# Ternary rounding in two GpSimd steps with the clamp on VectorE, all low halves on VectorE, and the loads of w1 and w2 behind the packs

### What does this kernel compute?

```python
# x: (64, 64, 256), ctx: (64, 64, 256), both f32
x = x + tanh(g_xattn[0]) * channel_attention(layernorm(x), ctx, ctx)   # 8 heads of 8 batch-local rows, softmax over 256 columns
x = x + tanh(g_ffn[0])   * bit_ffn(layernorm(x), w1, w2)               # w1 (1024, 256), w2 (256, 1024)
x = x + tanh(g_xattn[1]) * decayed_summary_layernorm(layernorm(x), ctx)
x = x + tanh(g_ffn[1])   * lora_experts(layernorm(x), Wg, W1, W2, W3, A1, B1, A2, B2, A3, B3)  # top 2 of 8

def weight_quant(w):                       # inside bit_ffn, for w1 and w2
    scale = 1.0 / clip(mean(abs(w)), 1e-5, None)
    return clip(round(w * scale), -1.0, 1.0) / scale
```

### What was edited?

The rounding of a ternary matrix on GpSimd becomes two steps without minimum and maximum; VectorE then clamps the rounded bf16 matrix, for w1 between two maxima late in attention, for w2 behind the turned xq. The low halves of W1 and W3 move from GpSimd to VectorE, between those of A and B. The loads of w1 and w2 move from ScalarE's queue to SyncE's, w1 behind the packs of tile 1 and w2 behind those of tile 2; the stores of the parts of tiles 1 and 2 are interleaved with tile 1's packs. ScalarE copies the first maxima before it sums w1, and sums w2 after the 16th exponential.

```diff
-LOW_POOL, LOW_DVE = ("W1", "W3"), ("A1", "A3", "B1", "B3", "W2", "A2", "B2")
+LOW_DVE = ("A1", "A3", "W1", "W3", "B1", "B3", "W2", "A2", "B2")
...
-            store_parts(0)
+            store_parts(0, 1)
+            store_parts(0, 0)
             load_pack(sp, 0, range(0, 3))
             sp.dma_start(ident[:, :], t["ident_dram"]).then_inc(sem("ident_in"), 16)
-            store_parts(1)
-            load_pack(sp, 1, range(6))
+            store_parts(1, 1)
+            store_parts(2, 1)
+            store_parts(1, 0)
+            load_pack(sp, 1, range(3))
+            store_parts(2, 0)
+            load_pack(sp, 1, range(3, 6))
             load_values(0)
-            store_parts(2)
+            load("w1")
             load_pack(sp, 2, range(6))
-            store_parts(3)
+            for k in (1, 0):
+                store_parts(3, k)
             load_values(1)
+            load("w2")
             load_pack(sp, 3, range(6))
...
             t["high_half"](pool, "W3")
             copy_values(3)
-            t["low_half"](pool, nc.gpsimd, "W1")
-            t["low_half"](pool, nc.gpsimd, "W3")
...
             load_pack(act, 0, range(3, 6))
-            for n in ("w1", "w2"):
-                act.dma_start(t["nat"][n][:, :, :], t[n + "_dram"]).then_inc(prep("in_" + n), 16)
             normalize(2)
             kvs_turned()
             normalize(3)
+            copy_maxima(0)
             absolute_sum(0)
-            copy_maxima(0)
-            absolute_sum(1)
...
+                    if i == 15:
+                        absolute_sum(1)
...
-            nc.gpsimd.tensor_scalar(w, w, tmp[:, 8 + j:9 + j], 1.0, ALU.mult, ALU.min).then_inc(prep("clamped"), 1)
-            pool.wait_ge(prep("clamped"), 2 * j + 1)
-            nc.gpsimd.tensor_scalar(w, w, -1.0, ROUND, ALU.max, ALU.add).then_inc(prep("clamped"), 1)
-            pool.wait_ge(prep("clamped"), 2 * j + 2)
-            nc.gpsimd.tensor_scalar(out, w, -ROUND, 1.0, ALU.add, ALU.mult).then_inc(prep("ternary"), 1)
+            nc.gpsimd.tensor_scalar(w, w, tmp[:, 8 + j:9 + j], ROUND, ALU.mult, ALU.add).then_inc(prep("rounded"), 1)
+            pool.wait_ge(prep("rounded"), 2 * j + 1)
+            nc.gpsimd.tensor_scalar(out, w, -ROUND, 1.0, ALU.add, ALU.mult).then_inc(prep("rounded"), 1)
...
+            def ternary_clamped(j):
+                out = t[("w1T", "w2T")[j]]
+                dve.wait_ge(prep("rounded"), 2 * j + 2)
+                V.tensor_scalar(out, out, 1.0, -1.0, ALU.min, ALU.max).then_inc(prep("ternary"), 1)
...
                 x_turned(0)
-                for n in ("A1", "A3", "B1", "B3"):
+                ternary_clamped(1)
+                for n in LOW_DVE[:6]:
                     low_half(n)
                 hidden_scaled(0, 0)
...
                 if n in (18, 26):
                     inverse_mean((n - 18) // 8)
+                if n == 24:
+                    ternary_clamped(0)
```

More of the change, by code:

```diff
@@ L224, in load_values, with store_parts @@
                 sp.dma_start(v_in[:, 2 * j:2 * j + 2, :], t["values_dram"][j]).then_inc(sem(f"v_in{j}"), 16)
[L227 to L231, removed]
+            def store_parts(T, k):
+                parts_ready(sp, k, T)
+                sp.dma_start(parts_dram[T, 3 * k:3 * k + 3].rearrange("t r l -> r t l"), parts[:, T, 3 * k:3 * k + 3, :]
+                             ).then_inc(sem(f"parts_out{T}"), 16)
             def load_ones():
@@ L799, in low_half @@
                 eng.wait_ge(prep("high_act"), HIGH_ACT.index(n) + 1)
-            ops.tensor_tensor(t[n + "_lo"], nat[n][:, :, :], t[n + "_hi"], ALU.subtract).then_inc(prep("low_pool" if n in LOW_POOL else "low_dve"), 1)
+            ops.tensor_tensor(t[n + "_lo"], nat[n][:, :, :], t[n + "_hi"], ALU.subtract).then_inc(prep("low_dve"), 1)
         def high_half(pool, n):
@@ L1482, in low_ready @@
             def low_ready(*names):
-                for order, done in ((LOW_POOL, "low_pool"), (LOW_DVE, "low_dve")):
-                    last = max((order.index(n) + 1 for n in names if n in order), default=0)
-                    at_least(pe, prep(done), last)
+                pe.wait_ge(prep("low_dve"), max(LOW_DVE.index(n) + 1 for n in names))
             PARTS = ((0, 0), (1, 0), (0, 1))
```

### What did one profiled run look like?

How to read it: one execution, slowest core, us unless ns; L and a number is a source line. 1 busy time by engine, 2 the same in 40 slices (tenths; PEclk the granted TensorE clock), 3 DMA queues, 4 the chain that set the end, 5 groups by cost and what they waited for, 6 DMA issues and landing times. The chain is left out here.

```text
span 267.8 us, 4270 instructions; the slowest of 8 cores (264.0 to 267.8 us)
## 1 busy us (share of the span) xinstructions
PE 188.4 (70%) x1560; PEld 125.9 (47%) x1562; DVE 179.5 (67%) x391; ACT 98.5 (37%) x200; POOL 125.4 (47%) x149
## 2 busy tenths in 40 slices
PE   0065057688689845881039878989859599999995
PEld 0051013233242312450036456977747458888884
DVE  5779268694478887979974718878966536345651
ACT  7212046584445751900602662334213041242400
POOL 4568250299999986031521006945621101655500
PEclk9999999995789985786555799999997759999999
DMA  5399456799910200000000000000000010000001
GB/s 144 99 206 285 121 176 185 183 275 310 354 62 5 70 19 2 0 0 0 1 0 0 2 0 0 4 0 2 1 2 0 0 39 2 0 2 1 4 0 40
DMA packets 9635, 17.39 MB, mean 65 GB/s; under 512 B 1725, under 2 KB 6142, under 8 KB 9358
## 3 DMA queue, kind: packets, MB, share of 16 engines
q1 hardware_dynamic: 8910, 14.57, 18.9%
q10 hardware_dynamic: 704, 2.56, 3.9%
HBM read 14.89 MB, written 2.16 MB: 64 GB/s over the span
## 5 line engine op out<-in xcount | busy, mean ns | idle before, releaser
L493 DVE TENSOR_REDUCE neg_max<-bank 128x4 f32<-128x1024 f32 x32 | 37.7, 1219 | 19.3 <-PE bank L518 19.2
L434 ACT ACTIVATE probs<-bank 128x512 f32<-128x512 f32 x64 | 35.1, 598 | 25.9 <-PE bank L518 24.9
L518 PE MATMUL bank<-pack 64*128 64x256 bf16 x256 | 28.0, 336 | 21.5 <-DMA pack<-parts_scratch 10.0
L1494 PE MATMUL bank<-first,halves 128*128 128x256 bf16 x336 | 39.4, 273 | 1.6 <-ACT first L960 1.6
L1494 PEld LDWEIGHTS bank<-first,halves 128*128 128x128 bf16 x336 | 33.0, 98 | 5.8 <-issue 1.8
L1494 PE MATMUL bank<-early,halves 128*128 128x256 bf16 x216 | 33.2, 314 | 2.3 <-DVE first L1126 2.3
L859 POOL TENSOR_TENSOR first<-first,early 128x256 f32<-128x256 f32 x14 | 11.9, 850 | 43.2 <-DVE first L1126 28.5
L518 PEld LDWEIGHTS bank<-pack 64*128 64x128 bf16 x256 | 10.9, 106 | 43.4 <-DMA pack<-parts_scratch 10.5
L1126 DVE TENSOR_TENSOR first<-first,bank 128x256 f32<-128x256 f32 x28 | 11.6, 417 | 25.5 <-ACT first L960 17.4
L1494 PEld LDWEIGHTS bank<-early,halves 128*128 128x128 bf16 x216 | 22.8, 112 | 10.3 <-DVE first L1126 4.1
L582 PE MATMUL bank<-probs,values 128*32 128x256 f32 x256 | 23.6, 447 | 1.5 <-ACT rest_of L407 1.3
(11 more groups left out here) (207 smaller groups left out, 325.4 us busy)
## 6 DMA issues: line engine op xcount, KB each, us to landing
pack<-parts_scratch SPq DMA_DIRECT2D x21, 128.0 KB, 3.1
first<-in_L_ffn_w_dram ACTq DMA_DIRECT2D x2, 1024.0 KB, 10.4
first<-in_L_ffn_W_dram SPq DMA_DIRECT2D x2, 896.0 KB, 10.4
spare<-in_L_ffn_B_dram SPq DMA_DIRECT2D x2, 896.0 KB, 15.8
parts_scratch<-early SPq DMA_DIRECT2D x8, 192.0 KB, 3.6
rows<-in_rows_dram SPq DMA_DIRECT2D x4, 256.0 KB, 4.9
pack<-in_L_ffn_W_dram SPq DMA_DIRECT2D x1, 896.0 KB, 17.9
pack<-in_L_ffn_A_dram SPq DMA_DIRECT2D x1, 896.0 KB, 9.8
```

The costliest lines, as they stand in the source:

```text
L434: nc.scalar.activation(probs[:, i % PROBS, :, :].rearrange("p a q -> p (a q)"), s2[:, place_of_head[i] % 3, :], ACT.Exp, scale=SCALE).then ...
L493: nc.vector.tensor_reduce(neg_max[:, T % 2, :, h, :, 0], s1[:, 2 * (n % 2):2 * (n % 2) + 2, :].rearrange("p b (m l) -> p b m l", m=2), AX. ...
L518: return nc.tensor.matmul(out, pack[rows, T, side, h, k * P:(k + 1) * P], pack[rows, T, 1 - side, h, :], start=True, stop=True)
L1494: last = mm(out, lhs[a], rhs[b], start=start and i == k == 0, stop=stop and 3 * i + k == n - 1, skip_group_check=True)
```

### What were the times without the change?

| | us |
|---|---|
| median of 3 runs | 268.66 (268.2 to 273.01) |
| profiled execution, its own time | 269.49 |
| its span, slowest core | 267.8 (cores: 264.0 to 267.8) |
| TensorE matmul busy | 188.4 (70%) |
| VectorE (DVE) busy | 179.5 (67%) |
| ScalarE (ACT) busy | 98.5 (37%) |
| GpSimd (POOL) busy | 125.4 (47%) |

### Did it help?

Change in run time: +2.8%.

The changed kernel takes 276.11 us (median; 275.34 to 277.4), the kernel before 269.51 us in the same runs. The ratio is 1.0277, with a 95% interval of 1.0192 to 1.0363: slower by 2.8%, or 7.4 us; the interval reaches from just under 2% to 3.6%. The ratio is taken over the fast executions alone, so it gives more than the 6.6 us by which the two medians differ.

A forecast was written before the change was run, and what follows sets the result against it. One chain was taken to set the end: packs feed score matmuls, attention feeds the first bit-linear layer on VectorE, experts follow. 268.7 - 3.3 (front) - 2.3 (bit-linear layer) = 263.1 us; predicted 263, range 258 to 268.

The forecast's parts named there:

- the second of those below: Front, tile 1's maxima: weights arriving earlier delay them by about 1 us more, cutting a 4.3 us gain to 3.3.
- the fifth: Attention to first bit-linear layer: 5.29 us wait for xq goes, VectorE gains 4.8 and saves 1.8; net gain 2.3 us.
- the packs of tile 1 come early: Front: pack 1 is issued from about 21.5 us instead of 27.45, and PE goes on near 28.5 instead of 34.85.
- The exponentials start near 34.8 us instead of 39.1: Front, ScalarE: w1 lands near 32.5 us, its sum takes 1.91, then exponentials start; 4.3 us sooner.
- The sum of w2 falls into a wait between tiles: Attention, ScalarE: the moved sum of w2 falls into a wait between tiles; 1.91 us for a sum.
- 1.4 + 4.0: VectorE behind xqT: A1 and A3 need some 1.4 us instead of 3.23; low halves of W1 and W3 add 4.0.
- GpSimd's rounding in two steps becomes quick: GpSimd, per matrix: two slow steps, 7.09 us for one of them, become one quick one.
- The way to slower that the prediction named: Maxima of tiles 1 and 2: some 4 us more each, VectorE's 4.8 us not hidden; about 272 us, chance 0.04.

The follow-up runs named there:

- the engine part alone: The kernel before with only the two-step rounding, the clamp and all low halves on VectorE, queues and sums unchanged: 271.16 us, ratio 1.0088.

### Why was the prediction wrong?

Forecast were 263 us and a gain of 5.6 us; the change cost 7.4 us. One step, the second of those below, turned the sign; another, the fifth, was wrong by a smaller amount.

1. *Without w1 and w2 beside them the packs of tile 1 come early, and TensorE goes on near 28.5 us instead of 34.85.* Right: 29.35 us, where it had stood 8.59 us for the pack and now stood 2.87.

2. *Weights that arrive earlier should delay the maxima of tile 1 by about 1 us more.* This is the step that failed, and it is the main cause of the measured outcome. The maxima of each tile travel as a 16 KB load from ScalarE's queue, and the first exponential of the tile can't be computed before it lands. Moving w1 and w2 to SyncE's queue, in among the packs, and with the earlier packs all later weights forward, put megabytes of weights ahead of it. TensorE waited 5.36 us for tile 0's maxima and 9.56 us for tile 1's, 14.9 us in total against 3.4 us before on the slowest core; tile 1's load took 13.0 us, and 4.4 us in the kernel before, though both issued it at 48.7 us. With the new queue order alone the kernel took 275.0 us, 2.0% more than before. Over the eight cores these waits add up to 10.8 to 14.9 us, and to 3.4 to 6.2 us before. With the weights held back until each maxima load had landed, and the sum of w1 moved, the changed kernel took 264.97 us, 1.1% less than before, and the loads landed in 2 to 3 us. With the hold for tile 1 alone it took 273.15 us, and the long wait moved to tile 2.

   The profile before held the number that was needed. Tile 2's maxima took 7.7 us there (63.21 to 70.89), with the DMA engines busy throughout (share 1.01). The prediction gave no row for its 1 us; in the kernel before, tile 1's load had met the weights only at their start. It also never counted tile 0's, which now share the engines with w1 and tile 2's packs.

   The Trainium skill, page "DMA: Bandwidth & Descriptors", section "Issuing engines are not separate DMA queues", says that DMAs from different issuing engines run on the same 16 DMA engines and interleave. The trace agrees: a queue of its own did not spare the small load the 13.0 us.

3. *The exponentials start near 34.8 us instead of 39.1.* Missed: 39.02 us, for the same reason. The sum of w1, which the step was built on, was over by 36.1 us; tile 0's maxima landed at 38.4.

4. *The sum of w2 falls into a wait between tiles.* Right: its 1.91 us lie in the wait for tile 1's maxima.

5. *Removing the 5.29 us for which TensorE waited on xq, the rounded input of the first ternary layer, outweighs what VectorE gets behind it, by 2.3 us.* Wrong in size and sign, though the wait did go. VectorE's stretch from the turned xq to the hidden layer grew from 7.4 to 11.4 us, so by 4.0 us and not 3.0: the pair A1 and A3 still ran beside GpSimd, so the four halves of A and W took 6.64 us, where 1.4 + 4.0 had been expected. (With GpSimd idle this pair does cost so little: it took 1.27 us in the kernel with the low halves of W1 and W3 back on GpSimd.) And the 5.29 us were the slowest core's; over the eight cores that wait was 0.5 to 5.3 us, 3.2 on average. By this sum the average core loses 4.0 - 3.2 = 0.8 us. With the engine part alone the kernel took 271.16 us, 0.9% more; the mean of its eight spans rose by 0.3 us and the longest by 2.4. The average core reached the hidden layer at 109.7 us in both kernels, but the cores now spread from 105.9 to 112.3 us where they had lain between 108.7 and 110.9, and the slowest core is the time. The granted clock sets them apart: the same stretch of matmuls ahead of xq took 13.3 us on the four cores granted 0.61 to 0.62 of full speed, which came last, and 9.07 us on the four at full speed. In the kernel before, a core that had lost time to a low clock there waited that much less for xq, 0.54 us against 3.0 to 5.3 us, so removing the wait gave the slow cores little. With the low halves of W1 and W3 back on GpSimd the changed kernel took 272.17 us, about 3 us less.

6. *GpSimd's rounding in two steps becomes quick.* Right: 1.97 and 1.90 us per matrix in place of 7.17, 7.09 and 1.90. That the 12 us per matrix act only through VectorE's stretched steps and the wait for xq was forecast too. In the kernel before, the slow rounding of w2 put GpSimd's low halves of W1 and W3 (90.38 us, for 7.15) beside VectorE's last steps toward xq, which took 2.63 and 3.90 us there and 0.17 and 0.62 us in the changed kernel. With GpSimd's own step held up behind the halves too, this was 6 us on the way to xq, and the 5.29 us wait.

The way to slower that the prediction named, the weights saturating the DMA engines while two tiles' maxima travel, is what happened, with tiles 0 and 1 in place of 1 and 2. It was priced at 4 us each and given a chance of 4%; the waits were 5.4 and 9.6 us. The price lay in the trace, in tile 2's 7.7 us, and the issue times of both queues, set side by side, would have shown that the new order brings tiles 0 and 1 into such a stretch.

The granted clock added to this, and the prediction has no term for it. The same stretch of TensorE's work took 12.13 us at 0.72 of full speed on the slowest core of the changed kernel, and 9.06 us at full speed on that of the kernel before; ScalarE waited 3.1 us more for TensorE's scores there (3.09 + 5.26 against 2.77 + 2.52). Seven of eight cores had the lower clock in that stretch in the changed kernel's trace, two in that of the kernel before; on the mean of the cores the stretch took 12.1 and 9.9 us. Each is one execution, and the cause is open: with all maxima loads kept out of the traffic, where TensorE waited at most 1.1 us for one, seven cores had it too, and the stretch took 12.6 us on the mean of the cores, so the lower clock is not what holding the weights repaired.

### What carries over to other kernels?

When bulk loads move earlier, list every small transfer that something waits for, with its issue time, and price each by its latency in a stretch where the DMA engines are full, not by its median. A bulk load that nobody needs yet is best issued behind the landing of the small one: one wait in the issuing queue took a load from 13 to 2 us here. But protect every such load: with one of them held clear, the long wait moved to the next. And before moving work from an idle engine to the one behind a wait, look at that wait on all cores: what the slowest core gains there the average core may not, and a wait that all cores have in common can hide other delays, here those of a low clock, that show once it is gone.

### What did the runs show of the hardware?

- A 16 KB load landed 1.9 to 3.0 us after its issue with the weights held back, and 7.7 to 13.8 us with megabytes of weights issued ahead on the other queue.
- GpSimd's `tensor_scalar` on 128x2048 f32 took 7.09 to 7.17 us with a minimum or maximum among its two operations, and 1.90 to 1.97 us with multiply and add alone.
- VectorE's `tensor_scalar` on 128x512 took 5.77 us in the kernel before, ending 0.3 us behind GpSimd's 7.09 us step, and 0.48 us in the changed one with GpSimd idle. On the other seven cores of the kernel before it took 3.55 to 4.92 us and also ended 0.3 us behind that step, so it was held to the end of GpSimd's instruction and not slowed in proportion. The clamp of 128x2048 bf16 took 0.68 us with GpSimd idle (w1's), and w2's, issued among GpSimd's high halves, 0.68 us on the slowest core of two kernels and 2.22 to 2.23 us on that of three; both values occur on different cores of one kernel. The Trainium skill, page "GPSIMD Engine Reference", section "Key points", says that GpSimd shares its SBUF interfaces with VectorE, with contention for VectorE's instructions in a 2-port mode or with two SBUF inputs. These rows agree in that VectorE is delayed beside GpSimd; which mode the instructions were in, they don't show.
- The same matmuls (TensorE's stretch from the turned denominators to the turned factors) took 9.06 to 9.07 us at a granted clock of 1.00 and 13.25 to 13.28 us at 0.61 to 0.62, a mix of the levels of 2.4 and 1.2 GHz, in every kernel of this case.
